# Eight matrix products halved by adding weight blocks on DVE, and value products issued for two key blocks at once

## What was changed

In the folding loop, the heads from the third on (six of eight) get their four Wo blocks added in pairs on DVE, in place, as one operation of 128x1024; PE then runs two products instead of four. In the attention loop the value products of a slot are held back until a pair of key blocks is complete (or the diagonal block is reached), and those of both slots are issued together, at the same place ahead of the fourth score piece.

```diff
--- before.py
+++ after.py
@@ -46,6 +46,7 @@
 WBUFS = 3
 WO_BUFS = 4
 HEADS_AT = (0, 2, 5, 8)
+PAIRED_FROM = 2
 
 H1, D1 = 32, 16
 PAIRS = H1 // 2
@@ -356,7 +357,7 @@
         dve_step, act_step, pool_step = sem("dve_step"), sem("act_step"), sem("pool_step")
         mask_ready = sem("mask_ready")
         wq_hi_ready, wq_ready = map(sem, ("wq_hi_ready", "wq_ready"))
-        mw_done, mw_hi_ready, mw_ready = map(sem, ("mw_done", "mw_hi_ready", "mw_ready"))
+        wo_paired, mw_done, mw_hi_ready, mw_ready = map(sem, ("wo_paired", "mw_done", "mw_hi_ready", "mw_ready"))
         q0_done, q0_ready, q0_exp, q0_relu, sig_ready, prod_ready, den_ready, sig_scaled = map(
             sem, ("q0_done", "q0_ready", "q0_exp", "q0_relu", "sig_ready", "prod_ready", "den_ready", "sig_scaled"))
         sigt_done, sigt_hi_ready, sigt_ready = map(sem, ("sigt_done", "sigt_hi_ready", "sigt_ready"))
@@ -540,6 +541,12 @@
                 dve.tensor_tensor(wq_lo[:, k, :], wq_raw[:, k, :], f32(wq_hi[:, k, :]), ALU.subtract)\
                    .then_inc(wq_ready, 1)
 
+            def pair_wo(h):
+
+                dve.wait_ge(wo0_in[h % WO_BUFS], 16 * (h // WO_BUFS + 1))
+                w = wo0_raw[:, h % WO_BUFS]
+                dve.tensor_tensor(w[:, 0:2], w[:, 0:2], w[:, 2:4], ALU.add).then_inc(wo_paired, 1)
+
             def mw_low(h):
                 dve.wait_ge(mw_hi_ready, h + 1)
                 dve.tensor_tensor(mw_lo[:, h, :], Y0[h % 2], f32(mw_hi[:, h, :]), ALU.subtract).then_inc(mw_ready, 1)
@@ -610,12 +617,22 @@
                     dve.tensor_copy(masks[:], mask_raw[:]).then_inc(mask_ready, 1)
                 if i < NT:
                     q_bias(i)
+                if i == 1:
+                    pair_wo(4)
+                if i == 2:
+                    pair_wo(7)
                 for h in range(first, min(first + 2, last)):
                     mw_low(h)
                 if i + 2 < NT:
                     pre_norm(0, i + 2)
                 if i < NT:
                     sigma(i)
+                if i == 0:
+                    pair_wo(2)
+                    pair_wo(3)
+                if i == 1:
+                    pair_wo(5)
+                    pair_wo(6)
                 for h in range(first + 2, last):
                     mw_low(h)
                 if 2 <= i:
@@ -1216,12 +1233,17 @@
                     if i == 0:
                         pe.wait_ge(m_in, 16)
                     for h in range(HEADS_AT[i], HEADS_AT[i + 1]):
-                        pe.wait_ge(wo0_in[h % WO_BUFS], 16 * (h // WO_BUFS + 1))
+                        terms = G0
+                        if h >= PAIRED_FROM:
+                            pe.wait_ge(wo_paired, h - PAIRED_FROM + 1)
+                            terms = 2
+                        else:
+                            pe.wait_ge(wo0_in[h % WO_BUFS], 16 * (h // WO_BUFS + 1))
                         if h >= 2:
                             pe.wait_ge(mw_ready, h - 1)
-                        for g in range(G0):
+                        for g in range(terms):
                             ins = pe.matmul(Y0[h % 2], m_raw[:, h], wo0_raw[:, h % WO_BUFS, g],
-                                            start=(g == 0), stop=(g == G0 - 1), skip_group_check=True)
+                                            start=(g == 0), stop=(g == terms - 1), skip_group_check=True)
                         ins.then_inc(mw_done, 1)
                 if 2 <= i:
                     t = i - 2
@@ -1487,21 +1509,24 @@
             pe.wait_ge(qt_act, 2 * NT)
             pe.wait_ge(qt_dve, 2 * NT)
             batch = 0
-            before = None
+            unsummed = []
             for t, kb, p, after, steps_back, e in slots:
                 if kb == 0 and p == 0:
                     pe.wait_ge(shift_in[t % 2], 64 * (t // 2 + 1))
                 for g in range(4):
-                    if g == 3 and before is not None:
-                        values(*before)
+                    if g == 3 and unsummed and (unsummed[-1][2] % 2 or unsummed[-1][2] == unsummed[-1][1]):
+                        for waiting in unsummed:
+                            values(*waiting)
+                        unsummed = []
                     for u, step in steps_back[g]:
                         back(u, step)
                     if t is not None:
                         s2_piece(4 * batch + g, t, kb, p, g)
                     for item in after[g]:
                         s1_item(*item)
-                before = (batch, t, kb, p) if t is not None else None
-                batch += t is not None
+                if t is not None:
+                    unsummed.append((batch, t, kb, p))
+                    batch += 1
                 for u, step in steps_back[4]:
                     back(u, step)
                 if e is not None:
```

## What the kernel has to compute

```python
# layer 0: the heads of a group of G = 4 share one retrieved vector
q_sel = sig_q[:, :, ::G, :]                       # 8 heads of 128
retrieved = einsum('bshd,hde->bshe', q_sel, M) / den
output = repeat(retrieved, G, axis=2).reshape(b, s, H * D) @ Wo.T

# layer 2: causal attention with alibi, 32 query heads of 16, one key and value head
scores = einsum('bqhd,bkd->bhqk', q, k) * scale
probs = softmax(where(causal, scores + alibi, -1e30), axis=-1)
attn = einsum('bhqk,bkd->bqhd', probs, v).reshape(B, S, H)
return attn @ Wo
```

## Baseline

| | before |
|---|---|
| median of 3 executions | 839.04 us (838.04 to 840.97) |
| the profiled execution: time, span | 836.72 us, 834.9 us |
| PE busy | 782.8 us, 94% |
| DVE busy | 491.5 us, 59% |
| ACT busy | 371.6 us, 45% |
| POOL busy | 247.5 us, 30% |
| mean granted clock of TensorE | 0.986 of full |

### One profiled run, no edit

How to read it: one execution, slowest core, us unless ns; L and a number is a source line. 1 busy time by engine, 2 the same in 40 slices (tenths; PEclk the granted TensorE clock), 3 DMA queues, 4 the chain that set the end, 5 groups by cost and what they waited for, 6 DMA issues and landing times.

```text
span 834.9 us, 10347 instructions
## 1 busy us (share of the span) xinstructions
PE 782.8 (94%) x3920; PEld 541.8 (65%) x3920; DVE 491.5 (59%) x913; ACT 371.6 (45%) x647; POOL 247.5 (30%) x216
## 2 busy tenths in 40 slices
PE   5999998899999899999899899999999999999894
PEld 3558887777787678777788555656555454445773
DVE  4455865445412446453466687877877887244654
ACT  3343555332242422322344344655565656885122
POOL 0114555544355565341500020022000103021124
PEclk9999999999999999999999899999999999999998
DMA  9722001422323132210000110000100000000011
GB/s 332 309 71 115 1 1 38 159 85 75 114 76 114 42 110 102 87 38 2 1 1 2 53 40 1 2 2 2 49 3 1 2 1 1 13 1 1 0 39 63
DMA packets 11697, 44.86 MB, mean 54 GB/s; under 512 B 1952, under 2 KB 2848, under 8 KB 10368
## 3 DMA queue, kind: packets, MB, share of 16 engines
q1 hardware_dynamic: 11648, 44.21, 14.9%
HBM read 41.84 MB, written 2.10 MB: 53 GB/s over the span
## 4 chain that ended last, share of the span: by engine, by line
PE 62%; DVE 12%; issue 4%; POOL 4%; ACT 3%; POOLq 0%; ACTq 0%; PEldq 0%; DVEq 0%
PE psum L1403 9%; PE psum L1303 8%; PE psum L1415 8%; PE psum L1163 7%; PE psum L1165 6%; PE psum L1164 6%; DVE hid_lo L585 6%; PE psum L1168 5%; PE psum L1192 3%; PE psum L1194 3%; PE psum L1193 3%; PE psum L1306 2%; PE psum L1406 2%; DVE rowmax L688 2%; ACT hid_hi L809 1%
## 5 line engine op out<-in xcount | busy, mean ns | idle before, releaser
L688 DVE TENSOR_REDUCE rowmax<-psum 128x1 f32<-128x512 f32 (+3 forms) x304 | 185.5, 656 | 47.4 <-PE psum L1306 32.0
L999 ACT ACTIVATE probs<-psum 128x512 f32<-128x512 f32 x288 | 162.1, 602 | 101.6 <-PE psum L1403 61.5
L1018 POOL TENSOR_TENSOR rstd<-ve,mhalf 128x1 f32<-128x1 f32 x64 | 37.2, 582 | 337.4 <-DVE ve L509 329.2
L585 DVE TENSOR_TENSOR hid_lo<-hid,hid_hi 128x512 fp32r<-128x512 f32 x28 | 75.3, 2690 | 92.8 <-ACT hid_hi L809 92.8
L1303 PE MATMUL psum<-kt,qt 128*128 128x512 f32 (+3 forms) x384 | 128.5, 392 | 0.2
L1403 PE MATMUL psum<-qt,kt 128*128 128x512 f32 x288 | 124.7, 455 | 1.1 <-issue 0.6
L1053 POOL TENSOR_TENSOR wf_lo<-wf_raw,wf_hi 128x1536 fp32r<-128x1536 f32 x28 | 98.5, 3517 | 83.7 <-ACT wf_hi L809 83.6
L809 ACT ACTIVATE wf_hi<-wf_raw 128x1536 fp32r<-128x1536 f32 x28 | 41.6, 1486 | 131.2 <-PE psum L1165 125.6
L1403 PEld LDWEIGHTS psum<-qt,kt 128*128 128x128 f32 x288 | 54.1, 192 | 59.8 <-ACT probs L999 48.3
L1192 PE MATMUL psum<-mt_hi,wf_hi 128*128 128x512 f32 x224 | 87.7, 391 | 2.0 <-POOL wf_lo L1053 1.7
L1194 PE MATMUL psum<-mt_hi,wf_lo 128*128 128x512 f32 x224 | 87.2, 389 | 0.0
(11 more groups left out here) (154 smaller groups left out, 1324.7 us busy)
## 6 DMA issues: line engine op xcount, KB each, us to landing
wf_raw<-in_wf SPq DMA_DIRECT2D x28, 768.0 KB, 4.3
wo_raw<-in_wo SPq DMA_DIRECT2D x9, 1024.0 KB, 9.3
x<-in_x SPq DMA_DIRECT2D x8, 256.0 KB, 10.9
wq_raw<-in_wq SPq DMA_DIRECT2D x4, 512.0 KB, 6.5
out<-x SPq DMA_DIRECT2D x8, 256.0 KB, 2.0
we_raw<-in_we SPq DMA_DIRECT2D x4, 382.0 KB, 4.0
wkv_raw<-in_wkv SPq DMA_DIRECT2D x1, 1088.0 KB, 5.1
qbias<-in_c_qbias SPq DMA_DIRECT2D x1, 768.0 KB, 6.6
```

Source lines behind the costliest of these rows:

```text
L585: dve.tensor_tensor(hid_lo[:, c % 2, :], hid[:, c % 2, :], f32(hid_hi[:, c % 2, :]), ALU.subtract)\
L688: dve.tensor_reduce(rowmax[:, b, part, q, j:j + nh], s1_bank(use)[:, 0:nh * kw].rearrange("p (h k) -> p h k", h=nh), X, ALU.max)\
L999: act.activation(probs[:, use % P_BUFS, :], s2_bank(use), ACT.Exp).then_inc(p_ready, 1)
```

## Timing with the edit

The edit saved 0.6% of the run time.

| | before | after |
|---|---|---|
| median of 4 executions | 839.36 us (838.04 to 840.97) | 833.49 us (831.06 to 834.97) |
| ratio, 95% interval | | 0.994 (0.9918 to 0.9963) |
| the profiled execution: span | 834.9 us | 829.2 us |
| PE busy | 782.8 us | 764.6 us |
| DVE busy | 491.5 us | 502.2 us |

The kernel became 5.9 us faster, where 13 us were forecast. Over 25 later executions the median of before was 837.42 us, and against that median the change gives 3.9 us. The products of six of the eight heads are halved, from 24 to 12.

A forecast was written before the change was run, and what follows sets the result against it. The prediction took PE to bound the kernel in both the folding and the attention. From 839 us it took 7 us for the folding and 6 us for the value products, giving 826 us, range 819 to 834.

The forecast's parts named there:

- the waits that the folding brings: Folding: shorter products leave less time to hide the bias, sigma and splits; 2 to 4 us come back as waits.
- Halving the products of six heads takes 10.3 us off PE: Folding: half of a head's 3.4 us of products is 1.7 us, so six heads give back 10.3 us.
- the price of an addition: Folding: six 128x1024 additions on DVE, about 1.2 us each, 7.3 us that PE does not see directly.
- A merged burst saves 0.45 us: Attention, value products: a merged group saves 0.13 us filling plus 0.21 entry plus 0.11 exit, about 0.45 us.
- 24 mergers ahead of the last tile save 11 us: Attention: of 32 mergers, 24 stand ahead of the last query tile and save 11 us where PE is the bound.
- DVE and ACT take 5 us back, ACT in the last tile: Attention: ACT starves by up to 0.7 us in each of eight last-tile pairs, DVE waits for scores; 11 less 5.
- The strongest way to the other side: Folding and attention: DVE bounds both, ACT starves in last tile; bursts cost 8 us, folding gives 5; 842 us; slower 0.05.

## Afterwards

### Why the prediction was wrong in size

The main cause of the 5.9 us is the folding with pairs added on DVE. With the additions alone the kernel ran in 0.9961 of the time of before (0.9944 to 0.9979), 3.3 us faster; with the bursts of value products alone in 1.0006 (0.9986 to 1.0026), no change. The prediction had the direction, and 833.5 us lies just inside its range of 819 to 834, but of its 13 us only 5.9 came. In the traces the folding gave 4.0 us instead of 7, and the bursts in the attention 0.3 instead of 6. What failed are two terms of the sum: the waits that the folding brings, put at 2 to 4 us, took 6.3; and of the 11 us that the bursts were to save ahead of the last query tile, with 5 us put down as lost, nearly all was lost or never there.

- *Halving the products of six heads takes 10.3 us off PE, and waits give 2 to 4 us back.* The 10.3 us were right. But 6.3 us came back: from the first folding product to the first output product the time fell from 44.16 to 40.19 us only. The step that failed here is the price of an addition, read from a row of the same size with one operand in PSUM (1.23 us). Alone an addition does take 1.22 us; but four of the six stand right behind sigma, where GpSimd begins its own product of two tensors in SBUF, and there a pair took 4.56 us and GpSimd's product 3.31 instead of 2.40. When GpSimd's product was shrunk to eight columns, the pair took 2.36 us, and 4.0 us of the folding's loss were gone. So about 4 of the 6.3 us come of the two engines hindering each other, with the waits and the lowered clock behind it; the 2.4 us left are what was forecast.
- This agrees with the Trainium skill, SBUF — State Buffer, section Who interferes with whom: a DVE instruction with two SBUF inputs contends with a GpSimd instruction that reads SBUF. The same page calls the pair of ports that the two share an exclusive lock; that the first one holds it for its whole instruction, it says of another kind of DVE instruction (the 2-port modes). The trace doesn't show turns as such, but its times fit them: the first addition starts at 29.20 and GpSimd at 29.36, and 1.2 us for DVE, then 2.4 for GpSimd, then 1.2 for DVE come to 4.8, measured 4.56.
- *The prediction left the clock out.* The late DVE held ACT's scaling and the low parts of the folded matrices, and PE idled 2.97 us ahead of the fifth head. The granted clock then fell to 0.82 and 0.61 of full in the next two stretches of 3 us, and four products and twelve transposes took 1.8 us longer. With GpSimd's product shrunk the wait was 0.78 us and the clock stayed full. In the iteration with that wait the change gave back 4.9 of its 5.15 us.
- *A merged burst saves 0.45 us, and 24 mergers ahead of the last tile save 11 us.* The burst itself was sized rightly: sixteen records took 1.85 us where two eights take 1.98. The transitions were sized from one place, with score products on both sides, and taken for all. In query tiles 1 to 3 a merger gave 0.33 us, so that 24 of them are worth 8 us and not 11. In query tiles 1 to 6 of before at least 21 groups of value products stand behind a mask product of 128 columns and not behind a score product. They start 0.16 us behind it, where score products mostly start 0.04 us behind such a mask, so that the way in costs 0.12 us there and not 0.21; with it the estimate is 0.13 + 0.12 + 0.11 = 0.36 us.
- The Trainium skill, TensorEngine Tiling (Array Packing), section Key Properties, says that a change of tiling mode drains the engine. The rows show a cost that fits, though not the draining itself: the step from a score product into a group of 32-column products took 0.44 us where a piece takes 0.23.
- *DVE and ACT take 5 us back, ACT in the last tile.* The loss was there, but larger and elsewhere. The last tile took 46.17 us with bursts and 46.06 us with its products slot by slot: nothing. Tiles 4 to 6 lost 2.3 us, though they hold 16 mergers, because DVE falls behind with the row maxima. PE then waited for banks (3.0 instead of 1.3 us in tile 4) and, in tile 6, 1.92 instead of 0.77 us for the shifts; behind that wait the clock fell, and a burst took 3.45 us instead of 1.85. With row maxima over a quarter of the keys the bursts saved 4.4 us in tiles 1 to 6 instead of 0.5. With short maxima PE waited for the shifts in tile 6 only with the bursts (1.09 us, without them not at all), so the bursts do delay DVE; that they do it by keeping new scores from it is argued and not shown. Of the 8 us that these 24 mergers were worth, 3.5 stay unexplained.
- *The strongest way to the other side, 842 us with DVE the bound in both places.* A late DVE was at work in both places. But for the folding this way allowed a gain of 5 us, and 4.0 came; for the bursts it put a loss of 8 us, where they came out even, and ACT did not starve in the last tile. What was right of it belonged in the sum and not beside it.

### What to carry to other kernels

Work moved from PE to another engine is priced in the place where it will stand: look which engine runs at that moment with operands in the same memory, and what queues behind it. A new wait of PE can cost more than its length, because the clock can fall behind it, as here behind the new waits of 1.92 and 2.97 us in every trace that has them. The length alone doesn't tell: in unchanged code a wait of 2.66 us was followed by full clock in before and by 0.63 in after, one of 2.37 us by 0.59 in before and full clock in after. Merging groups of one kind of product saves transitions, but an engine that feeds on the other kind can fall behind; here the gain was real only where that engine had time to catch up.

### What was not expected of the hardware

- Two float32 additions of 128x1024 on DVE, both inputs in SBUF, took 4.56 us beside GpSimd's product of two SBUF tensors, and 2.36 us when that product had eight columns. GpSimd's took 3.31 us instead of 2.40.
- The granted clock fell after waits of 2.97 us (0.62 and 0.65 in the 4 us behind it, in the two traces that have it) and of 1.92 us (0.57 to 0.68 in three traces), and not after waits of 0.78, 1.04 and 1.09 us. But it also stayed full after waits of 1.87 us (in before and in after) and once after 2.66 us, and it was 0.70 in the 4 us behind a wait of only 1.13 us in after.
- In the attention, times of whole query tiles repeat within 0.2 us between executions of the same code, as 52.61, 52.68 and 52.79 us for tile 6 in three kernels that are alike there, while whole executions of one kernel differ by up to 6 us (834.95 to 840.77 for before).
